# A graph network's first block: two edge layers rewritten as one software pipeline

## The chip, the cores and the metric

The kernel runs on one core of a Trainium2 chip. Five engines work side by side, each on its own instruction queue, and meet at semaphores: PE (matrix products and transposes, into PSUM), DVE (vector arithmetic), ACT (activations, copies, and issue of stores), POOL (here above all the issue of indirect loads) and SP (issue of other transfers). The metric is the device time of one execution in microseconds (us), from the first to the last work of the core; lower is better. The kernel before takes 9082.07 us, the median of three runs (9075.61 to 9082.17).

## The reference, cut to what matters

Four graph layers work on 100,000 nodes of 64 features with 25,000 edges, each behind a residual and a layer norm. The first is a U-net of six blocks of two message-passing layers, with a top-k selection of nodes after blocks 0 and 1. The change lies in block 0, which is this:

```
def mp_block(bi, x, src, dst, ew, emask, n_nodes):
    for l in range(N_MP):
        msg = jnp.where(emask[:, None], ew[:, None] * x[src], 0.0)
        agg = jax.ops.segment_sum(msg, dst, num_segments=n_nodes)
        h = jnp.concatenate([x, agg], axis=-1)
        h = jax.nn.relu(h @ W1[bi, l] + b1[bi, l])
        h = h @ W2[bi, l] + b2[bi, l]
        x = x + h
    return (x, ew)
...
score = jax.nn.relu(x @ w / jnp.linalg.norm(w))
topv, perm = jax.lax.top_k(score, k)
```

Each layer gathers rows by source, adds them up by destination, and runs two small matrix products with a residual. The score of every node then decides which half is kept.

## The kernel before, in words

Most nodes have no incoming edge: their aggregate is zero, and they are "dense" chunks, which block 0 works off earlier. The 25,000 edges, sorted by destination, are 49 chunks of 512 columns (`ECH`), held in SBUF as X: features are partitions and edges are columns, the first 64 partitions for the edge's source and the last 64 for its destination. A loop of 7 bodies (`BODIES`) with 7 chunks each (`UN`) works off one layer.

A layer (numbered 0 and 1 within block 0) does this for each chunk:

- POOL, `gather` (L389), issues four indirect loads of 128 rows each from a table of sums in device memory, the aggregate at each edge's source, after copying their indices into a ring of seven (L380). SP, `own_rows` (L394), loads the chunk's own rows of that table.
- PE, `turn` (L404), waits for both loads and transposes them into the PSUM bank pGA; ACT, `layer_act_0` (L437), copies pGA into sGA.
- PE, `layer_pe_1` (L422, L423): first product, from X and sGA into pH. ACT, `layer_act_1` (L443): bias and ReLU into sH. PE, `layer_pe_2` (L431): second product, into pY. DVE, `layer_dve` (L448): bias and residual, added into X.
- Layer 0 only: the sums that layer 1 will gather. SP, `sums_sp` (L294), loads a row of keep flags; DVE, `sums_dve` (L328), runs a scan along the edges; PE, `sums_pe` (L348), transposes it into pA; ACT, `sums_act` (L359, L366), copies it out and stores it to the table.
- Layer 1 only: the scores. PE, `edge_scores_pe` (L610), multiplies the updated X by the pooling vector, into two rows of pY again; ACT, `edge_scores_act` (L616, L618), copies and stores them.

sGA, pH, sH, pY and pA exist once each. Between layers everything meets: POOL starts layer 1 when the whole table of layer 0 is stored, and the selection starts when every score is stored.

The order on each engine is written out in `body`. With `first` set, PE's order for a chunk u is: score of u-1, first product of u, turn of u+1, second product of u, sums of u-1; the first turn of a body stands alone ahead of it, and the last sums or score alone behind it. So the second product of a chunk stands just behind the first product of the same chunk, with the ReLU of ACT between them, and the next first product stands behind the score, which needs the residual of DVE. SP's order is fixed too: own rows of a chunk, then its keep row, and the keep row of chunk c waits (L226) until the scan of chunk c-2 is done.

`pipeline` (L690 to L714) is a helper that other stages use: it takes stages of a lag and a function, and at step s calls each function for chunk s minus its lag; the first two bodies and the last one are unrolled, a loop covers the rest.

Of the kernel before, what the change touches and what calls it, by code (L numbers as in the profile page):

```python
# [41 lines left out]
BODIES = ECH // UN  # L42
# [18 lines left out]
def build(nc, x, src, dst, edge_attr, edge_weight, w1, b1, w2, b2, pool_w, r_w1, r_b1, r_w2, r_b2, out):  # L61
    with ExitStack() as ctx:
# [288 lines left out]
        def sums_act(act, p, kk, u, table, func=ACT.Copy, factor=None):  # L351
            S = p["S"]
            if p["masked"]:
                factor = KEPT2
            j = S * ECH + kk * UN + u
            act.wait_ge(tab_out[u], 16 * (S * BODIES + kk))
            act.wait_ge(a_turned, j + 3)
            if factor is None:
                nc.scalar.activation(SAT[:, u, :, :].rearrange("p t f -> p (t f)"), pA[:, 0:TPC * C], func).then_inc(a_copied, 1)  # L359
            else:  # L360
                for t in range(TPC):
                    ins = nc.scalar.activation(SAT[:, u, t, :], pA[:, t * C:(t + 1) * C], func,  # L362
                                               scale=factor[:, bass.ds((kk * UN + u) * TPC + t, 1)])
                ins.then_inc(a_copied, 1)
            act.wait_ge(a_copied, j + 1)
            act.dma_start(table[cols(kk, u), :].rearrange("(t p) f -> p t f", p=P), SAT[:, u, :, :]).then_inc(tab_out[u], 16)  # L366
# [386 lines left out]
        def edge_bodies(eng, f):  # L753
            with eng.Fori(0, BODIES) as kk:
                for u in range(UN):
                    f(kk, u)
# [1 line left out]
        block = ctx.enter_context(nc.Block())  # L758


        def unet(eng, summed, layer_start, body, top_k, bars, settle=None):

            def layers(b, fused, first=False, scored=False):
                for m in range(2):
                    layer_start(b, m)
                    with eng.Fori(0, BODIES) as kk:  # L770
                        body(b, m, kk, fused[m], first, scored)
            for b in range(2):
                summed(2 * b)
                layers(b, (True, False), first=b == 0, scored=True)
                if settle is not None:
                    settle(b)
                barrier(eng, bars + 2 * b)
                top_k(b)
                barrier(eng, bars + 2 * b + 1)
            summed(4)  # L780
            with eng.Fori(2, BLOCKS - 1) as b:
                layers(b, (True, True))
            layers(BLOCKS - 1, (True, False))
# [334 lines left out]
        def _(act):  # L1118
# [26 lines left out]
            def body(b, m, kk, fused, first, scored):  # L1145
# [15 lines left out]
                for u in range(UN + 1):  # L1161
# [11 lines left out]
                    if u > 0:  # L1173
# [4 lines left out]
                        if scored and not first:  # L1178
                            dense_scores_act(act, b, m, kk, u - 1)

            def layer_start(b, m):
                hold(act, w_in, weights_count(b, m))

            def settle(n):
# [1 line left out]
                    hold(act, dx_out[u], 32 * BODIES * (n + 1))  # L1186
                hold(act, sc_out, 16 * DCH * (n + 1))
                hold(act, se_out, 16 * ECH * (n + 1))
            unet(act, lambda S: edge_bodies(act, lambda kk, u: sums_act(act, sums(S), kk, u, TAB[0])), layer_start, body, lambda n: None, 4, settle)
            barrier(act, 8)  # L1190
            edge_norm("act", act, Q_RES1, summed=lambda kk, u: sums_act(act, sums(S_L1A), kk, u, TAB[0], ACT.Relu))
            barrier(act, 9)
# [58 lines left out]
        def _(pe):  # L1251
# [60 lines left out]
            ins.then_inc(from_pe, 1)  # L1312
            barrier(pe, 3)

            def layer_start(b, m):
                hold(pe, w_in, weights_count(b, m))

# [49 lines left out]
            def top_k(n):  # L1367
# [9 lines left out]
                if n == 1:  # L1377
# [3 lines left out]
                        ins = nc.tensor.transpose(pY[:, half * DCH:(half + 1) * DCH], BLK[5][:, NODES + half * P:NODES + (half + 1) * P],  # L1381
                                                  IDENT[0:DCH, 0:DCH])
                    ins.then_inc(from_pe, 1)
            unet(pe, lambda S: edge_bodies(pe, lambda kk, u: sums_pe(pe, sums(S), kk, u)), layer_start, body, top_k, 4)
            barrier(pe, 8)
            edge_norm("pe", pe, Q_RES1, summed=lambda kk, u: sums_pe(pe, sums(S_L1A), kk, u))
            barrier(pe, 9)
# [49 lines left out]
        def _(v):  # L1437
# [152 lines left out]
            v.sem_inc(to_sp, 1)  # L1590
            barrier(v, 3)

            def layer_start(b, m):
                hold(v, w_in, weights_count(b, m))

# [98 lines left out]
                link(tt(F_, M_, S_, ALU.mult))  # L1694
                v.sem_inc(to_sp, 1)

            unet(v, lambda S: sums_dve_alone(v, sums(S)), layer_start, body, top_k, 4)
            barrier(v, 8)


# [69 lines left out]
```

## Time and profile before

| what | value |
|---|---|
| median of three runs | 9082.07 us |
| profiled execution, own time | 9079.7 us |
| its span, first to last instruction | 9077.7 us |
| PE busy | 73% of the span |
| DVE, POOL | 50%, 49% |
| ACT | 34% |

The profiled execution lies 2.4 us below the median. Block 0's two edge layers take 1264.6 to about 1880 us of the span, some 7%. Busy shares of the whole span say little about them, since other stages have other limits; the windows, waits and timelines of those 615 us are what to read. The two relation layers of a later graph layer, at 7500 to 8040 us, gather with the same instructions.

### The profile page before, as it was taken

The numbers are of one execution on the slowest core, as the hardware profiler recorded it, in microseconds if no ns is written. First come the engines' busy times: TensorE is split into PE (matmuls) and PEld (weight loads), VectorE is DVE, ScalarE is ACT, GpSimd is POOL, SyncE is SP. The second block draws the span as 40 slices with busy tenths as digits, with TensorE's granted clock in tenths as the row PEclk, the third lists the DMA queues.
The fourth block names the chain that finished last, engine by engine and source line by source line (L and its number), as shares of the span: only waits on it lengthen the run. The fifth ranks groups of instructions, "written<-read, shape, count | busy, mean of one in ns | idle before, by whom it ended". The sixth has DMA issues, their size and how long they took to land.

```text
span 9077.7 us, 126984 instructions
## 1 busy us (share of the span) xinstructions
PE 6665.0 (73%) x23020; PEld 3305.0 (36%) x23020; DVE 4567.5 (50%) x7132; ACT 3095.2 (34%) x6766; POOL 4449.0 (49%) x5110
## 2 busy tenths in 40 slices
PE   5677757734999516999999999988853467766973
PEld 1222223212333213444444444433441353345752
DVE  6632343156543476667557666754362362036652
ACT  0033322202434202444444444443330244335751
POOL 0177747702544104554646555575517277732556
PEclk9899978966999757999999999999965579987985
DMA  0144433206654106455445444543232544344541
GB/s 21 45 136 136 131 96 78 45 10 170 164 144 118 58 18 157 106 127 131 109 106 143 117 109 121 137 110 94 70 88 64 126 126 133 104 122 147 180 123 41
DMA packets 1469558, 967.25 MB, mean 107 GB/s; under 512 B 1042925, under 2 KB 1170519, under 8 KB 1469185
## 3 DMA queue, kind: packets, MB, share of 16 engines
q1 hardware_dynamic: 792472, 560.64, 22.2%
q10 hardware_dynamic: 551498, 270.96, 10.2%
q0 software_dynamic: 125440, 134.09, 8.0%
q8 instruction: 43, 0.70, 0.0%
q14 instruction: 105, 0.85, 0.0%
HBM read 680.27 MB, written 292.73 MB: 107 GB/s over the span
## 4 chain that ended last, share of the span: by engine, by line
PE 49%; issue 16%; POOL 16%; DVE 8%; ACT 3%; DMA 2%; SPq 2%; ACTq 2%; DVEq 1%; POOLq 1%
POOL SCR L389 12%; PE pH L422 6%; PE pY L431 5%; PE pH L423 5%; PE pDY L569 4%; PE pDH L558 4%; PE pSE L569 3%; PE pSC L558 2%; PE pGA L404 2%; PE pA L348 2%; DVE SA L328 2%; POOL LKR L389 2%; POOL out L1110 1%; PE pY L610 1%; PE pDH L478 1%
## 5 line engine op out<-in xcount | busy, mean ns | idle before, releaser
L389 POOL DMA_INDIRECT SCR<-sums,IST x2744 | 2816.9, 1027 | 878.1 <-issue 643.2
L380 POOL COPY IST<-SUMI 128x4 int32 x784 | 219.0, 279 | 2469.4 <-DMA sums<-SAT 1488.6
L348 PE MATMUL pA<-IDENT,SA 64*128 64x64 f32 x3528 | 468.1, 265 | 600.7 <-DVE SA L328 405.6
L577 DVE SCALAR_TENSOR_TENSOR SCR<-pDY,SCR 128x512 f32<-128x512 f32 x448 | 336.4, 751 | 967.7 <-PE pDY L569 966.2
L437 ACT ACTIVATE sGA<-pGA 128x512 f32<-128x512 f32 x588 | 350.8, 597 | 1231.3 <-PE pGA L404 1089.4
L404 PE MATMUL pGA<-IDENT,SCR 128*128 128x128 f32 x2940 | 493.4, 295 | 363.1 <-DMA SCR<-sums,IST 244.9
L448 DVE SCALAR_TENSOR_TENSOR X<-pY,WED,X 128x512 f32 x588 | 440.5, 749 | 546.9 <-PE pY L431 546.7
L422 PE MATMUL pH<-X,WED 128*128 x1176 | 641.0, 627 | 65.0 <-ACT sGA L437 64.9
L348 PEld LDWEIGHTS pA<-IDENT,SA 64*128 64x128 f32 x3528 | 341.7, 165 | 913.2 <-issue 913.2
L404 PEld LDWEIGHTS pGA<-IDENT,SCR 128*128 128x128 f32 x2940 | 381.9, 151 | 721.4 <-issue 718.4
L431 PE MATMUL pY<-sH,WED 128*128 128x512 f32 x1176 | 623.3, 612 | 28.4 <-ACT sH L443 28.4
L423 PE MATMUL pH<-sGA,WED 128*128 128x512 f32 x1176 | 612.6, 603 | 0.0
L443 ACT ACTIVATE sH<-pH,WED 128x512 f32<-128x512 f32 x588 | 404.2, 687 | 571.6 <-PE pH L423 571.6
L328 DVE TENSOR_TENSOR_SCAN SA<-SCR,SA,X 64x512 f32<-64x512 bf16 x343 | 437.3, 1275 | 288.0 <-ACT X L1211 223.9
L328 DVE TENSOR_TENSOR_SCAN SA<-SK,SA,ZT 64x512 f32<-64x512 bf16 x392 | 500.0, 1276 | 87.7 <-DVE ZT L320 86.2
L497 DVE SCALAR_TENSOR_TENSOR SCR<-pDY,WDD,SCR 128x512 f32<-128x512 f32 x196 | 147.2, 751 | 777.6 <-PE pDY L486 777.6
L558 PE MATMUL pDH<-SCR 128*128 128x512 f32 x896 | 503.1, 644 | 38.7 <-DVE SCR L552 37.3
L359 ACT ACTIVATE SAT<-pA 128x256 f32<-128x256 f32 x343 | 130.6, 381 | 1092.1 <-PE pA L348 1092.0
L569 PE MATMUL pDY<-sDH,SCR 128*128 128x512 f32 x896 | 467.4, 603 | 45.5 <-ACT sDH L564 45.4
L389 POOL DMA_INDIRECT SCR<-sums_and_attrs,IST x392 | 383.3, 978 | 117.5 <-issue 92.2
L389 POOL DMA_INDIRECT SCR<-in_x,IST x392 | 371.3, 947 | 123.3 <-issue 117.0
L564 ACT ACTIVATE sDH<-pDH,SCR 128x512 f32<-128x512 f32 x448 | 307.6, 687 | 273.2 <-ACT SAT L362 210.9
(276 smaller groups left out, 12024.5 us busy)
## 6 DMA issues: line engine op xcount, KB each, us to landing
SCR<-edge_factors SPq DMA_DIRECT2D x980, 128.0 KB
SCR<-dense_and_x_cols SPq DMA_DIRECT2D x394, 256.0 KB, 2.8
dense_and_x_cols<-SCR ACTq DMA_DIRECT2D x392, 256.0 KB, 2.9
sums<-SAT ACTq DMA_DIRECT2D x735, 128.0 KB, 2.7
SCR<-sums SPq DMA_DIRECT2D x735, 128.0 KB
SCR<-dense_factors SPq DMA_DIRECT2D x396, 128.0 KB, 3.3
SCR<-sums,IST POOLq DMA_INDIRECT x2744
SK<-keep_row SPq DMA_DIRECT2D x539, 64.0 KB
```

Of the source, the lines that this page charges most:

```text
L328: nc.vector.tensor_tensor_scan(SA[0:C, SLOT[u], :], factors(p, u)[0][0:C, :], data, SA[0:C, SLOT[u - 1], COLS - 1:COLS], ALU.mult, ALU.add ...
L348: ins = nc.tensor.transpose(pA[:, t * C:(t + 1) * C], SA[0:C, SLOT[u], t * P:(t + 1) * P], IDENT[0:C, 0:C])
L389: pool.indirect_dma_start(dest(u, t), None, table, bass.IndirectOffsetOnAxis(IST[:, u, n, t:t + 1], 0)).then_inc(rows_in[u], 16)
L404: ins = nc.tensor.transpose(pGA[:, t * P:(t + 1) * P], GA[:, u, t, :, :].rearrange("p g f -> p (g f)"), IDENT[:, :])
L422: nc.tensor.matmul(pH[:, :], WE[:, 0, :], X[:, cols(kk, u)], start=True, stop=False)
L423: nc.tensor.matmul(pH[:, :], WE[:, 1, :], sGA[:, :], start=False, stop=True).then_inc(eh_ready, 1)
L431: nc.tensor.matmul(pY[:, :], WE[:, 2, :], sH[:, :], start=True, stop=True).then_inc(ey_ready, 1)
L437: nc.scalar.activation(sGA[:, :], pGA[:, :], ACT.Copy).then_inc(pga_free, 1)
L443: nc.scalar.activation(sH[:, :], pH[:, :], ACT.Relu, bias=BE[:, 0:1]).then_inc(eh_relu, 1)
L448: nc.vector.scalar_tensor_tensor(out=X[:, cols(kk, u)], in0=pY[:, :], scalar=BE[:, 1:2], in1=X[:, cols(kk, u)], op0=ALU.add, op1=ALU.add). ...
L558: nc.tensor.matmul(PDH[h][:, :], CW[:, s, 0:P], CX[:, h, :], start=True, stop=True).then_inc(dh_ready[h], 1)
L569: nc.tensor.matmul(PDY[h][:, :], CW[:, s, P:2 * P], SDH[h][:, :], start=True, stop=True).then_inc(dy_ready[h], 1)
```

## The change

`unet` gets one more argument, `lagged`, given by PE, ACT and DVE. For block 0 their loop over bodies becomes a `pipeline` over all 49 chunks. On PE a step s now runs: score of chunk s-3 (layer 1), first product of s-1, second product of s-2, turn of s, sums of s-3 (layer 0). ACT runs the score copy of s-3, the ReLU of s-1, the copy of s into sGA, and the table store of s-3. DVE runs residual and scan of s-2. SP and POOL keep their loops, instruction for instruction.

```diff
             def layers(b, fused, first=False, scored=False):
                 for m in range(2):
                     layer_start(b, m)
+                    if first and lagged is not None:
+                        pipeline(eng, BODIES, *lagged(m))
+                        continue
                     with eng.Fori(0, BODIES) as kk:
                         body(b, m, kk, fused[m], first, scored)
...
+            def lagged(m):
+
+                behind = [(3, lambda kk, u, c: edge_scores_act(act, 0, kk, u))] if m else []
+                summed = [] if m else [(3, lambda kk, u, c: sums_act(act, sums_behind(0, 0), kk, u, TAB[1]))]
+                return behind + [(1, lambda kk, u, c: layer_act_1(act, m, kk, u)), (0, lambda kk, u, c: layer_act_0(act, m, kk, u))] + summed
...
+            def lagged(m):
+
+                behind = [(3, lambda kk, u, c: edge_scores_pe(pe, 0, kk, u))] if m else []
+                summed = [] if m else [(3, lambda kk, u, c: sums_pe(pe, sums_behind(0, 0), kk, u))]
+                return behind + [(1, lambda kk, u, c: layer_pe_1(pe, m, kk, u)),
+                                 (2, lambda kk, u, c: layer_pe_2(pe, m, kk, u, 0 if m else None)),
+                                 (0, lambda kk, u, c: turn(pe, m + 1, kk, u))] + summed
...
+            def lagged(m):
+
+                def update(kk, u, c):
+                    layer_dve(v, m, kk, u)
+                    if m == 0:
+                        sums_dve(v, sums_behind(0, 0), kk, u, updated=(x_updated, 0))
+                return [(2, update)]
```

The order of instructions on PE, layer 1, inside the loop, before. A row that is not a product (REGISTER_ALU, ISA) only carries the wait written behind it; rows_in and own_in are the two loads, pga_read is sGA copied, eh_relu is the ReLU done, x_updated the residual done, se_copied the score copied.

```order
L404 MATMUL pGA<-IDENT,SCR 128x128 [waits rows_in2,own_in2,pga_read]
L404 MATMUL pGA<-IDENT,SCR 128x128 x3
L429 REGISTER_ALU [waits se_copied]
L431 MATMUL pY<-sH,WED 128x512 [waits x_updated,eh_relu]
L610 MATMUL pY<-X,PW 2x512 [waits x_updated]
L420 REGISTER_ALU
L422 ISA [waits eh_relu,pga_read]
L422 MATMUL pH<-X,WED 128x512
L423 MATMUL pH<-sGA,WED 128x512
L404 MATMUL pGA<-IDENT,SCR 128x128 [waits rows_in3,own_in3,pga_read]
```

And the same place in the loop now:

```order
L610 MATMUL pY<-X,PW 2x512 [waits x_updated]
L420 REGISTER_ALU
L421 REGISTER_ALU [waits pga_read]
L422 ISA [waits eh_relu]
L422 MATMUL pH<-X,WED 128x512
L423 MATMUL pH<-sGA,WED 128x512
L431 MATMUL pY<-sH,WED 128x512 [waits x_updated,eh_relu,se_copied]
L404 MATMUL pGA<-IDENT,SCR 128x128 [waits rows_in2,own_in2,pga_read]
L404 MATMUL pGA<-IDENT,SCR 128x128 x3
```

The second product (L431) has moved from behind the turn to ahead of it, where it belongs to an older chunk than the first product before it, and its score (L610) now follows behind the turn.

PE, layer 0, before, one chunk and the turn after it (scanned is the scan done, a_copied the earlier sums copied out):

```order
L431 MATMUL pY<-sH,WED 128x512 [waits x_updated,eh_relu]
L345 REGISTER_ALU
L348 MATMUL pA<-IDENT,SA 128x64 [waits scanned,a_copied]
L348 MATMUL pA<-IDENT,SA 128x64 x3
L420 REGISTER_ALU
L422 ISA [waits eh_relu,pga_read]
L422 MATMUL pH<-X,WED 128x512
L423 MATMUL pH<-sGA,WED 128x512
L404 MATMUL pGA<-IDENT,SCR 128x128 [waits rows_in4,own_in4,pga_read]
```

And now, one step (of the unrolled last body; the loop has the same order):

```order
L422 MATMUL pH<-X,WED 128x512 [waits eh_relu,pga_read]
L423 MATMUL pH<-sGA,WED 128x512
L431 MATMUL pY<-sH,WED 128x512 [waits x_updated,eh_relu]
L404 MATMUL pGA<-IDENT,SCR 128x128 [waits rows_in5,own_in5,pga_read]
L404 MATMUL pGA<-IDENT,SCR 128x128 x3
L348 MATMUL pA<-IDENT,SA 128x64 [waits scanned,a_copied]
L348 MATMUL pA<-IDENT,SA 128x64 x3
```

The second product has come ahead of the turn here too, and the sums behind the turn are two chunks further back than the product in front of it.

## Rows read from the trace of the kernel before

**Rows 1.** Windows: us, busy PE PEld DVE ACT POOL, PEclk, DMA; both layers, two stretches.
```profile
1264.60:1552.80 288.20, 210.54 (x686) 95.02 (x686) 99.44 (x98) 80.36 (x147) 215.18 (x245) 0.88 0.37 79
1552.80:1880.00 327.20, 233.34 (x588) 81.57 (x588) 36.80 (x49) 87.43 (x147) 195.67 (x245) 0.94 0.19 41
1284.00:1305.00 21.00, 15.00 (x56) 6.62 (x56) 8.10 (x8) 6.68 (x12) 16.33 (x20) 1.00 0.42 89
1312.00:1320.00 8.00, 6.66 (x18) 3.18 (x16) 0.00 (x0) 2.27 (x4) 6.45 (x9) 0.57 0.32 70
```

**Rows 2.** Chain of waits of 1264 to 1885 us: its shares by line.
```profile
by line: POOL SCR L389 25.5%; issue 17.7%; PE pY L431 9.5%; PE pH L422 9.1%; PE pY L610 8.3%; PE pH L423 7.5%; DVE X L448 6.1%; ACT sH L443 5.3%; POOL IST L380 2.4%; DMA SCR<-sums,IST 2.2%; DMA SCR<-bulk_keep 1.2%; PE pGA L404 1.0%; ACT sGA
```

**Rows 3.** Timeline, layer 1's steady cycle: start us, us, engine, line, op, [idle before <-releaser].
```profile
1807.64 1.12 PE L431 MATMUL pY<-sH,WED 128*128 128x512 f32 x2 [0.34 <-ACT sH L443]
1808.92 0.75 DVE L448 SCALAR_TENSOR_TENSOR X<-pY,WED,X 128x512 f32 x1 [5.14 <-PE pY L431]
1809.82 1.02 PE L610 MATMUL pY<-X,PW 128*2 x2 [1.05 <-DVE X L448]
1810.76 1.12 PE L422 MATMUL pH<-X,WED 128*128 x2
1812.59 0.60 PE L404 MATMUL pGA<-IDENT,SCR 128*128 128x128 f32 x4
```

**Rows 4.** Timeline of POOL: end of layer 0's gathers, first and last of layer 1.
```profile
1537.89 0.94 POOL L389 DMA_INDIRECT SCR<-sums,IST  x1 [0.30 <-issue]
1552.80 0.18 POOL L380 COPY IST<-SUMI 128x4 int32 x1 [13.97 <-DMA sums<-SAT]
...
1825.80 0.94 POOL L389 DMA_INDIRECT SCR<-sums,IST  x1 [0.31 <-issue]
```

**Rows 5.** Timeline: last turn of each layer, layer 0's last scan, SP's first selection load.
```profile
1540.82 0.63 PE L404 MATMUL pGA<-IDENT,SCR 128*128 128x128 f32 x4 [1.14 <-DMA SCR<-sums,IST]
1547.61 1.28 DVE L328 TENSOR_TENSOR_SCAN SA<-SK,SA,X 64x512 f32<-64x512 bf16 x1 [0.19 <-DVE X L448]
...
1865.54 0.60 PE L404 MATMUL pGA<-IDENT,SCR 128*128 128x128 f32 x4
1877.85 0.37 SPq L949 DMA_DIRECT2D SCR<-dense_scores  x1
```

**Rows 6.** Timeline of POOL: gathers without scans (second relation layer), first and last instruction.
```profile
7784.08 0.18 POOL L380 COPY IST<-SUMI 128x4 int32 x1 [14.93 <-DMA sums_and_attrs<-SAT]
...
8038.07 0.94 POOL L389 DMA_INDIRECT SCR<-sums_and_attrs,IST  x1 [0.30 <-issue]
```

**Rows 7.** Timeline of POOL: gathers with one scan per chunk, pipelined (first relation layer).
```profile
7498.12 0.18 POOL L380 COPY IST<-SUMI 128x4 int32 x1 [26.68 <-DMA sums_and_attrs<-SAT]
...
7768.20 0.95 POOL L389 DMA_INDIRECT SCR<-sums_and_attrs,IST  x1 [0.30 <-issue]
```

**Rows 8.** Timeline, layer 0: a scan on DVE and the gather instruction issued under it.
```profile
1325.08 1.28 DVE L328 TENSOR_TENSOR_SCAN SA<-SK,SA,X 64x512 f32<-64x512 bf16 x1 [0.21 <-DVE X L448]
1325.56 1.55 POOL L389 DMA_INDIRECT SCR<-sums,IST  x1 [0.30 <-issue]
```

**Rows 9.** Timeline, layer 0's steady cycle.
```profile
1293.06 0.63 PE L404 MATMUL pGA<-IDENT,SCR 128*128 128x128 f32 x4 [1.56 <-DMA SCR<-sums,IST]
1293.72 0.60 ACT L437 ACTIVATE sGA<-pGA 128x512 f32<-128x512 f32 x1 [1.50 <-PE pGA L404]
1294.69 0.75 DVE L448 SCALAR_TENSOR_TENSOR X<-pY,WED,X 128x512 f32 x1 [3.11 <-PE pY L431]
```

**Rows 10.** Timeline, layer 0: keep row and own rows on SP, and the turn that waited for them.
```profile
1400.57 1.34 DVE L328 TENSOR_TENSOR_SCAN SA<-SK,SA,X 64x512 f32<-64x512 bf16 x1 [0.32 <-DVE X L448]
1402.14 0.48 SPq L294 DMA_DIRECT2D SK<-keep_row  x1
1402.99 0.38 SPq L394 DMA_DIRECT2D SCR<-sums  x1
1405.51 0.63 PE L404 MATMUL pGA<-IDENT,SCR 128*128 128x128 f32 x4 [0.23 <-DMA SCR<-sums]
```

More of the change, by code:

```diff
@@ L758, in build, with unet @@
         block = ctx.enter_context(nc.Block())
-        def unet(eng, summed, layer_start, body, top_k, bars, settle=None):
+        def unet(eng, summed, layer_start, body, top_k, bars, settle=None, lagged=None):
             def layers(b, fused, first=False, scored=False):
@@ L1188, in settle @@
                 hold(act, se_out, 16 * ECH * (n + 1))
-            unet(act, lambda S: edge_bodies(act, lambda kk, u: sums_act(act, sums(S), kk, u, TAB[0])), layer_start, body, lambda n: None, 4, settle)
+            unet(act, lambda S: edge_bodies(act, lambda kk, u: sums_act(act, sums(S), kk, u, TAB[0])), layer_start, body, lambda n: None, 4, settle, lagged)
             barrier(act, 8)
@@ L1383, in top_k @@
                     ins.then_inc(from_pe, 1)
-            unet(pe, lambda S: edge_bodies(pe, lambda kk, u: sums_pe(pe, sums(S), kk, u)), layer_start, body, top_k, 4)
+            unet(pe, lambda S: edge_bodies(pe, lambda kk, u: sums_pe(pe, sums(S), kk, u)), layer_start, body, top_k, 4, lagged=lagged)
             barrier(pe, 8)
@@ L1695, in top_k @@
                 v.sem_inc(to_sp, 1)
-            unet(v, lambda S: sums_dve_alone(v, sums(S)), layer_start, body, top_k, 4)
+            unet(v, lambda S: sums_dve_alone(v, sums(S)), layer_start, body, top_k, 4, lagged=lagged)
             barrier(v, 8)
```

## The prediction, made before the changed kernel ran

> **What bounds the two layers now.** First I cut the run into windows, to find the stages that the change touches: layer 0 takes 288.2 us and layer 1 about 325 [rows 1]. The reader is to see that neither PE nor POOL is busy all the time in either. The chain of waits over both then shows two things at once, the gathers of POOL (L389, 25.5%) and a ring of PE, DVE and ACT work (L431, L422, L610, L423, L448, L443) [rows 2]. Timelines tell which belongs to which layer.
>
> Layer 1 is bound by its order. A chunk takes 5.89 us (DVE's residual sits idle 5.14 and works 0.75), and the ring goes: second product, residual 1.28 later, score 0.90 after that, first product 0.94 later, 1.83 to the end of its PE time at the turn; then PE waits for the ReLU, and the second product comes 0.94 after the turn began [rows 3]. POOL runs ahead until its ring of seven is full. It issues its last gather at 1825.8 (0.94 long, so done at 1826.7), yet the last turn is at 1865.5 and the selection's first load at 1877.85 [rows 4, 5].
>
> Layer 0 is bound by POOL. Its turn waits for the gathered rows in the steady cycle (1.56 us idle, released by the indirect load) [rows 9], and from the window's start to POOL's last gather it takes 1538.8 - 1264.6 = 274.2 us, 5.60 per chunk; 14.0 us of tail follow before POOL starts layer 1 [rows 1, 4].
>
> How fast POOL can go is shown by two later stages with the same four loads per chunk. With no scan beside it, it does 49 chunks in 8039.0 - 7784.1 = 254.9 us, 5.20 per chunk [rows 6]. With one scan per chunk, in a pipeline with lags, it needs 7769.15 - 7498.1 = 271.0 us, 5.53 per chunk [rows 7]. The difference is the scan: a gather instruction that starts 0.48 us after a scan takes 1.55 us and not 0.94, and ends 0.75 behind the scan's end [rows 8].
>
> **Layer 1, part by part.** No instruction of the steady cycle is added or removed; a chunk still has its turn, two products and score. What goes is PE's wait for the ReLU: the second product of s-2 finds a ReLU done a step earlier. What stays of the ring, since the score of a chunk must follow its residual and the next first product follows the score in PE's order, is 1.28 + 0.90 + 0.94 + 1.83 = 4.95 us per chunk [rows 3]. That is under POOL's 5.20, so POOL becomes the bound, by a margin of only 0.25. PE's own work in a step is 0.60 (turn) + 0.94 + 1.83 + 1.12 = 4.49 [rows 3]. SP has only own rows to load here and waits for turns seven chunks back.
>
> So POOL starts at 1552.8 as now, ends 254.9 later at 1807.7, and the last turn comes 1.99 after that, as layer 0 shows (1540.82 against 1538.83) [rows 4, 5, 6]: 1809.7 in place of 1865.5, a gain of 55.8 us.
>
> The tail is paid back a little. Now the first load of the selection comes 12.3 us after the last turn [rows 5], of which the ring's parts make 9.95 up to the end of the last score (0.94 + 1.28 + 0.90 + 0.94 for chunk 47, 1.83 + 0.94 + 1.28 + 0.90 + 0.94 for chunk 48 [rows 3]); 2.4 are left for its copy and store. After the change the first product of chunk 48 starts at about 1.6, behind a score, and ends at 3.4; the second product of chunk 47 follows, and its residual and score end at 6.5. Only when that score is copied, at some 7.3 (an estimate: the 0.60 of a copy of pGA [rows 9] and a handover), may the last second product start; 1.28 + 0.90 + 0.94 + 2.4 more make 12.9. **Cost 0.6.**
>
> **Layer 0.** POOL stays the bound, so the question is how the scans fall on its gathers. The row nearest to the new form is the pipelined stage with one scan per chunk, 271.0 us, which I take; that is 3.2 less than 274.2 [rows 1, 4, 7]. Bounds: 254.9 if no scan ever held a gather [rows 6], and 254.9 + 49 x 1.28 = 317.6 if every scan held one for its whole length [rows 6, 8].
>
> A new wait has to be ruled out. The keep row of chunk c waits on SP for the scan of c-2, and the own rows of c+1 are queued behind it; the lag moves that scan to a later place. Counted from turn c: sGA is ready at 1.26 [rows 9], the first product ends at 1.26 + 0.15 (a handover, as from residual to score) + 1.83 = 3.24 [rows 3], the second product of c-1 follows, its residual starts 1.28 later and takes 0.75, and its scan, 0.21 after it, ends at 6.76 [rows 3, 8]. From a scan's end to the turn fed by the own rows behind it is 1405.51 - 1401.91 = 3.60 [rows 10]. Turn c+2 can then come at 10.36, or 5.18 per chunk: under 5.53, by 0.35. It nearly touches, but doesn't bind.
>
> In the tail, the second product of the last chunk but one now waits behind the first product of the last one, and the residuals and scans of both queue up on DVE. From the last turn to POOL's start of layer 1 it is 12.0 us now, 3.9 of them from the end of the last scan (1548.9) on [rows 4, 5]. After: the scan of chunk 47 ends at 6.8 as worked out above, residual and scan of chunk 48 take another 0.75 + 0.21 + 1.28 and a handover, to 9.1; with 3.9 that is 13.0. **Cost 1.0.**
>
> The unrolled bodies add code to three engines but no work. I add nothing for it in layer 0, since the stage that I took its time from unrolls in the same way and its 271.0 us hold whatever that costs; in layer 1 POOL's lead of up to seven chunks hides a few us on PE, and without that cover they would be lost once.
>
> **The sum.** -55.8 + 0.6 - 3.2 + 1.0 = -57.4 against the profiled execution's own 9079.7 us, 2.4 under the median of the runs: **9022 us**.
>
> **The rule that speaks against it.** In the trace a scan on DVE holds a gather's issue to about the scan's end [rows 8]. The Trainium skill, page "SBUF — State Buffer", section "Who interferes with whom", has it that a DVE instruction with two SBUF inputs and a GpSimd instruction that reads SBUF shut each other out, the later one for the whole of the first. The row agrees with that; which of the two loses depends on where the lag puts the scans, and this is the third rival below.
>
> **The rivals.**
>
> 1. *PE's order still binds layer 1.* The margin of 4.95 against 5.20 is small. With half a microsecond more per step in handovers it would be 5.45: from its first turn at about 1560.6 (POOL's start, one chunk of 5.2, 1.99 to land and the start of the loop), 48 steps end at 1822, a gain of 43 and not 56. That gives **9035**. For it: everything in layer 1 hangs on one pY, shared by product and score. Against it: all parts of 4.95 are start-to-start times, handovers included. Chance 0.20.
>
> 2. *The slower side: PE's clock.* At the start of a body, after an idle PE, the granted clock is 0.57 of full, near its lower level of 1.2 GHz; inside bodies it is 1.00, the full 2.4 GHz, in spite of 1.5 us of wait before each turn [rows 1, 9]. If the new even rhythm, with a wait in every step, let it stay at the lower level, a step of layer 1 would be 2 x 4.49 = 9.0 us and one of layer 0 (0.63 + 0.4 for the sums, an estimate from the turn's four transposes, + 1.83 + 1.12) x 2 = 8.0: the last turns come 128 and 115 us later, together **9320**. It decides as soon as the wait per step is long enough for the clock to fall. Against it: the wait shrinks, to 0.7 us in layer 1 and 1.5 in layer 0. Chance 0.02.
>
> 3. *Scans fall on the gathers in every chunk of layer 0.* Scan and gather are tied to each other by the turn, so a bad phase would repeat. At 317.6 us layer 0 loses 43.4 and not wins 3.2: 9022 + 46.6 = **9069**, no measurable change. Against it: the two stages that show scans lose 0.33 to 0.40 per chunk, not 1.28. Chance 0.06.
>
> 4. *The gain goes nowhere,* since something else starts the selection: about **9080**. Against it: its first load comes 12.3 us after the last turn, with the last score and its store in between [rows 5]. Chance 0.02.
>
> **How the numbers follow.** My forecast has 0.70. About 0.2% (18 us) can be told from no change. Forecast and first rival are faster: 0.90, and 0.01 for a third rival that falls only on some chunks; third and fourth are the same: 0.07; the second is slower: 0.02. The range: at best layer 0 also runs at 254.9, 16 less than taken, 9006, and a little for the medians; at worst half a scan is lost per chunk (254.9 + 31.4, 15 more) and the first rival takes half its 13, some 9045. I give 9004 to 9048, which holds rival 1 and leaves out the others.
>
> **What would show it.** Layer 1's turns 5.2 us apart with POOL never waiting for a turn; its last turn near 1807 to 1810; PE's granted clock near 1.0 in both layers; layer 0's gathers in 255 to 285 us, with turns released by indirect loads and not by own rows; tails of 12 to 13 us; everything after the selection merely earlier. It is wrong if layer 1's turns are 5.4 us or more apart, if SP's own rows release layer 0's turns, or if the gather's mean length in layer 0 grows.

## The result, and the profile after

The changed kernel took 9017.42 us on the median (9007.07 to 9027.12), the kernel before 9078.97 beside it: a ratio of 0.9932, 95% interval [0.9919, 0.9944], a gain of 61.6 us. Forecast were 9022 us and a gain of 57.4. The profiled execution of the changed kernel took 9007.07 us, with a span of 9005.3. Lines up to L769 kept their numbers; below, they moved by three or more.

The windows of the two layers come first (columns as in [rows 1]):

```profile
1263.07:1553.95 290.88, 204.84 (x686) 94.83 (x686) 99.67 (x98) 75.58 (x147) 213.87 (x245) 0.92 0.37 78
1553.95:1823.77 269.82, 216.10 (x588) 77.44 (x588) 36.78 (x49) 91.53 (x147) 195.91 (x245) 0.98 0.22 49
```

Layer 0 takes 290.9 us where it took 288.2, and layer 1, up to the selection's first load, 269.8 where it took 325.05 (1877.85 - 1552.80, [rows 4, 5]). The granted clock rose from 0.88 to 0.92 and from 0.94 to 0.98. The chain of waits over both layers, its shares by line:

```profile
by line: POOL SCR L389 48.3%; issue 29.5%; PE pH L422 3.4%; POOL IST L380 3.1%; PE pH L423 2.9%; PE pY L431 2.8%; PE pGA L404 1.5%; DMA SCR<-bulk_keep 1.5%; ACT sGA L437 1.5%; DMA SCR<-sums,IST 1.4%; POOLq L380 0.8%; DVE SA L328 0.7%; DVE X
```

POOL's gathers went from 25.5% to 48.3%, and the ring of PE, DVE and ACT [rows 2] has all but left the chain. The timeline of a steady step of layer 1 shows why:

```profile
1795.66 0.63 PE L404 MATMUL pGA<-IDENT,SCR 128*128 128x128 f32 x4 [0.81 <-DMA SCR<-sums,IST]
1796.21 1.02 PE L610 MATMUL pY<-X,PW 128*2 128x512 f32 x2
1797.16 1.12 PE L422 MATMUL pH<-X,WED 128*128 128x512 f32 x2
1798.98 1.02 PE L431 MATMUL pY<-sH,WED 128*128 128x512 f32 x2
1800.04 0.75 DVE L448 SCALAR_TENSOR_TENSOR X<-pY,WED,X 128x512 f32<-128x512 f32 x1 [4.41 <-PE pY L431]
1800.75 0.63 PE L404 MATMUL pGA<-IDENT,SCR 128*128 128x128 f32 x4 [0.74 <-DMA SCR<-sums,IST]
```

These turns are 5.09 us apart (5.89 before, [rows 3]), and each waits 0.7 to 0.8 us for its gathers: POOL is the bound now. The products take 1.02 to 1.12 us in both kernels, so a faster clock is not what shortened this step.

The steady step is only part of layer 1's gain. In the old order a body ended with the residual and score of its last chunk, and the next body's first turn stood behind them on PE. Here are the last turn of a body and the first of the next one, before and then after:

```profile
1685.10 0.60 PE L404 MATMUL pGA<-IDENT,SCR 128*128 128x128 f32 x4
1695.56 1.12 PE L404 MATMUL pGA<-IDENT,SCR 128*128 128x128 f32 x4
```

```profile
1665.19 0.63 PE L404 MATMUL pGA<-IDENT,SCR 128*128 128x128 f32 x4 [0.67 <-DMA SCR<-sums,IST]
1671.17 0.63 PE L404 MATMUL pGA<-IDENT,SCR 128*128 128x128 f32 x4 [1.40 <-DMA SCR<-sums,IST]
```

Layer 1 has six such borders between its seven bodies. From turn to turn a border took 10.2 us on the mean before and takes 6.0 now; the 42 gaps inside bodies fell from 5.80 to 5.10 us on the mean. So of the 54.8 us by which the way from the first turn to the last got shorter (305.0 to 250.2), the borders give 25.5 and the inside of the bodies 29.3. The clock has its part at the borders: before, PE waited 0.34 to 1.06 us ahead of four of the products between the two turns shown, and the granted clock was 0.55 from 1695 to 1702 us, near its 1.2 GHz level; now it is 1.00 from 1565 to 1810 us.

The next fence is POOL's timeline, the end of layer 0's gathers, the start of layer 1, and layer 1's last gather, as in [rows 4]; the one after it has the ends of both layers on DVE, SP and PE, as in [rows 5, 10].

```profile
1534.98 0.95 POOL L389 DMA_INDIRECT SCR<-sums,IST  x1 [0.30 <-DMA sums<-SAT]
1553.95 0.18 POOL L380 COPY IST<-SUMI 128x4 int32 x1 [18.02 <-DMA sums<-SAT]
...
1808.95 0.94 POOL L389 DMA_INDIRECT SCR<-sums,IST  x1 [0.30 <-issue]
```

```profile
1537.11 1.28 DVE L328 TENSOR_TENSOR_SCAN SA<-SK,SA,X 64x512 f32<-64x512 bf16 x1
1538.62 0.49 SPq L294 DMA_DIRECT2D SK<-keep_row  x1
1539.41 0.38 SPq L394 DMA_DIRECT2D SCR<-sums  x1
1541.88 0.63 PE L404 MATMUL pGA<-IDENT,SCR 128*128 128x128 f32 x4 [1.43 <-issue]
1548.90 1.28 DVE L328 TENSOR_TENSOR_SCAN SA<-SK,SA,X 64x512 f32<-64x512 bf16 x1
...
1811.65 0.63 PE L404 MATMUL pGA<-IDENT,SCR 128*128 128x128 f32 x4 [1.53 <-DMA SCR<-sums,IST]
1823.77 0.37 SPq L952 DMA_DIRECT2D SCR<-dense_scores  x1
```

Layer 1's gathers take 1809.89 - 1553.95 = 255.9 us, the last turn is 1.76 behind them, and the first load of the selection (L952 now) 12.1 behind that. In layer 0 the last gather ends at 1535.93, but the last turn comes only at 1541.88. Between them the reader sees a scan that ends at 1538.39, the keep row that had waited for it, the own rows queued behind that, and 2.47 us on, the turn. The tail to layer 1 is 18.02, against 13.97 before.

PE's waits ahead of a turn, by what released them (us in total, times, longest us): three rows of layer 0, up to 1540 us, and the only one of layer 1.

```profile
PE pGA L404 <- DMA SCR<-sums,IST: 34.2, 19, 10.7
PE pGA L404 <- DMA SCR<-sums: 16.8, 11, 2.1
PE pGA L404 <- issue: 9.3, 8, 1.8
...
PE pGA L404 <- DMA SCR<-sums,IST: 50.0, 48, 10.5
```

In layer 0, 11 turns waited for own rows (3 before, for 1.0 us in all), and 8 more on "issue", where the profile shows no releaser; the last turn, at 1541.88, is a ninth of these, and its gathers had long been issued. Last, POOL's groups in layer 0, before and then after (busy us, mean ns of one):

```profile
L389 POOL DMA_INDIRECT SCR<-sums,IST x196 | 198.9, 1015 | 58.8 <-issue 45.3 <-POOL IST L380 12.6 <-PE pGA L404 0.9
L380 POOL COPY IST<-SUMI 128x4 int32 x49 | 16.3, 334 | 109.7 <-DMA sums<-SAT 109.5
```

```profile
L389 POOL DMA_INDIRECT SCR<-sums,IST x196 | 203.5, 1038 | 58.8 <-issue 45.9 <-POOL IST L380 12.6 <-DMA sums<-SAT 0.3
L380 POOL COPY IST<-SUMI 128x4 int32 x49 | 10.4, 213 | 108.5 <-DMA sums<-SAT 108.3
```

The gather's instruction grew from 1015 to 1038 ns (196 x 23 ns = 4.5 us lost), and the index copy shrank from 334 to 213 (49 x 121 ns = 5.9 us won): what the scans hold has moved from copies to gathers, and hardly become less. 29 of the 196 gathers took over 1.05 us, where it was 21 before. One scan and its gather after the change, to be set beside [rows 8]:

```profile
1439.32 1.28 DVE L328 TENSOR_TENSOR_SCAN SA<-SK,SA,X 64x512 f32<-64x512 bf16 x1 [0.32 <-DVE X L448]
1439.78 1.58 POOL L389 DMA_INDIRECT SCR<-sums,IST  x1 [0.30 <-issue]
```

### The profile page after: what moved, and what is told of

It reads as the page before. It is cut to its first block, busy times and chain, and to the rows that moved or that the text cites. A ratio compares the mean times of both kernels' runs of the same rounds, so it can differ in the third digit from the quotient of the medians.

```text
span 9005.3 us, 126472 instructions
## 1 busy us (share of the span) xinstructions
PE 6640.0 (74%) x23020; PEld 3297.0 (37%) x23020; DVE 4568.3 (51%) x7132; ACT 3090.1 (34%) x6766; POOL 4448.2 (49%) x5110
## 4 chain that ended last, share of the span: by engine, by line
PE 50%; issue 16%; POOL 14%; DVE 9%; ACT 4%; SPq 2%; DMA 2%; ACTq 2%; POOLq 1%; DVEq 1%
POOL SCR L389 11%; PE pH L422 5%; PE pH L423 5%; PE pY L431 5%; PE pDY L569 4%; PE pDH L558 4%; PE pSE L569 3%; PE pGA L404 3%; PE pSC L558 3%; PE pA L348 2%; DVE SA L328 2%; PE pDY L486 2%; PE pSE L486 2%; PE pSE L598 1%; PE pDH L478 1%
## 5 line engine op out<-in xcount | busy, mean ns | idle before, releaser
L448 DVE SCALAR_TENSOR_TENSOR X<-pY,WED,X 128x512 f32 (+1 forms) x588 | 440.1, 749 | 501.1 <-PE pY L431 500.9
L422 PE MATMUL pH<-X,WED 128*128 (+1 forms) x1176 | 635.8, 623 | 71.0 <-ACT sGA L437 71.0
L431 PE MATMUL pY<-sH,WED 128*128 128x512 f32 x1176 | 614.5, 604 | 1.2 <-ACT QT L616 0.7
L564 ACT ACTIVATE sDH<-pDH,SCR 128x512 f32<-128x512 f32 x448 | 307.6, 687 | 272.9 <-ACT SAT L362 211.2
```

What stands on the lines that cost most here:

```text
L422: nc.tensor.matmul(pH[:, :], WE[:, 0, :], X[:, cols(kk, u)], start=True, stop=False)
L431: nc.tensor.matmul(pY[:, :], WE[:, 2, :], sH[:, :], start=True, stop=True).then_inc(ey_ready, 1)
L448: nc.vector.scalar_tensor_tensor(out=X[:, cols(kk, u)], in0=pY[:, :], scalar=BE[:, 1:2], in1=X[:, cols(kk, u)], op0=ALU.add, op1=ALU.add). ...
```

## The experiments

**Theory A**, formed from these views: all of the gain is in layer 1, where POOL became the bound. Layer 0 is POOL's too, slowed by scans, so a better order gains nothing there, and its end got longer. Its rivals: layer 0's term is right but hidden by scatter; SP's order costs layer 0 its gain; and, since the profiled execution also won 18.3 us behind the selection's load (9077.7 - 1877.85 = 7199.9 before, 9005.3 - 1823.77 = 7181.5 after), the gain is partly somewhere else.

All profiles of the study in one table, in us. "Gathers" run from POOL's first copy of layer 0 to the end of the last gather, "tail" from there to the first copy of layer 1, "layer 1" from that copy to SP's first selection load, "behind" from there to the span's end.

| kernel | gathers | tail | layer 0 | layer 1 | behind |
|---|---|---|---|---|---|
| before | 274.2 | 14.0 | 288.2 | 325.1 | 7199.9 |
| e10_before_again | 276.3 | 14.2 | 290.6 | 324.1 | 7194.9 |
| e12_before_peeled | 276.0 | 13.9 | 290.0 | 323.5 | 7184.8 |
| changed | 272.9 | 18.0 | 290.9 | 269.8 | 7181.5 |
| e7_changed_again | 276.6 | 14.3 | 290.9 | 269.8 | 7185.2 |
| e1_layer1_only | 273.5 | 14.0 | 287.5 | 269.9 | 7184.3 |
| e2_layer0_only | 276.7 | 16.1 | 292.7 | 326.4 | 7192.6 |
| e11_layer0_again | 275.6 | 16.1 | 291.6 | 322.1 | 7181.9 |
| e3_own_rows_lead | 275.8 | 15.2 | 291.0 | 269.8 | 7195.4 |
| e4_score_twice | 275.7 | 19.9 | 295.6 | 294.7 | 7189.0 |
| e5_short_scan | 255.1 | 13.7 | 268.7 | 269.8 | 7190.4 |
| e9_short_scan_old_layer0 | 255.3 | 12.8 | 268.1 | 269.8 | 7186.4 |
| e6_scan_from_psum | 255.0 | 15.4 | 270.4 | 269.8 | 7188.9 |
| e8_psum_old_sp | 303.2 | 55.6 | 358.8 | 269.8 | 7182.3 |

**One layer alone.** e1_layer1_only keeps layer 0's old body, e2_layer0_only (with `m == 0`) layer 1's.

```diff
-                    if first and lagged is not None:
+                    if first and m == 1 and lagged is not None:
```

> Layer 0 keeps its old body, layer 1 runs as the pipeline. Theory A (read from the profile of the changed kernel): all of the gain is in layer 1, and layer 0's pipeline cost 2.7 us (its last gather is no sooner, and its tail is longer). Then layer 0 takes 288 us from POOL's first copy to layer 1's first copy, layer 1 takes 270 from there to the selection's first load, and the time is about 2.7 us under the changed kernel's, 9012 to 9018. Theory B (the prediction): layer 0's pipeline is worth 2.2 us, so this kernel is about 2 us slower than the changed kernel, 9018 to 9024.

> Layer 0 runs as the pipeline, layer 1 keeps its old body. Theory A: about 2.7 us slower than the kernel before (9079 to 9085), with layer 0 at 290 to 292 us and a tail of 17 to 18 us behind the last gather's end. Theory B: 2.2 us faster (9075 to 9078), with layer 0 at 286 and a tail of 15.

Measured: 9009.48 us for layer 1 alone, ratio 0.9931 [0.9918, 0.9945], and 9064.05 for layer 0 alone, ratio 0.9988 [0.9979, 0.9997]. By stages theory A is the nearer one: layer 1 alone has 287.5 and 269.9 us, layer 0 alone 292.7 with a tail of 16.1 (17 to 18 expected). By time both theories missed twice. Layer 1 alone came out under either range. Layer 0 alone was 13 us faster than the kernel before on the median, though in its profile (of an execution of 9075.08) neither of its two layers was faster. The gains of the two halves, 68 and 13, also add up to more than the whole change's 62. So something outside the two layers counted; it is taken up below.

**Layer 1's margin.** The score product is issued twice.

```diff
+            if b == 0:
+                nc.tensor.matmul(pY[0:2, :], PW[:, b, :], X[:, cols(kk, u)], start=True, stop=True)
             nc.tensor.matmul(pY[0:2, :], PW[:, b, :], X[:, cols(kk, u)], start=True, stop=True).then_inc(se_ready, 1)
```

> The score product of block 0's layer 1 is issued twice, which adds one product of about 0.9 us to each step of PE. The prediction's sum: PE's ring is 4.95 us against POOL's 5.20, a margin of 0.25, so the step becomes 5.85 and layer 1 grows by some 0.6 a chunk, 28 to 34 us (turns 5.8 to 5.9 apart). Rival D: the margin is the 0.6 to 0.8 us that each turn now waits for its gathers, as the wait's rows show (50.0 us in 48 turns), or more; then layer 1 grows by 0.2 a chunk, 0 to 12 us.

Layer 1 took 294.7 us, 24.9 more. PE's timeline of one step:

```profile
1789.37 0.60 PE L404 MATMUL pGA<-IDENT,SCR 128*128 128x128 f32 x4
1790.59 1.02 PE L611 MATMUL pY<-X,PW 128*2 x2 [0.62 <-DVE X L448]
1791.44 1.02 PE L612 MATMUL pY<-X,PW 128*2 x2
1795.07 0.60 PE L404 MATMUL pGA<-IDENT,SCR 128*128 128x128 f32 x4
```

The step is 5.70 us from turn to turn (5.58 to 5.87 over most of the layer), no turn waits in the steady part, and the score waits 0.62 for the residual. The added product took 0.85, so the changed kernel's own ring is some 4.85 us, against the 4.95 worked out ahead and POOL's 5.2. The growth lies between the two expectations, nearer to the sum's: rival D counted the wait ahead of a turn as slack, but part of it is only passed on to the wait for the residual.

**SP's order.** SP gets a pipeline as well.

```diff
+            def lagged(m):
+                behind = [] if m else [(3, lambda kk, u, c: sums_sp(sp, sums_behind(0, 0), kk, u))]
+                return [(0, lambda kk, u, c: own_rows(sp, m + 1, kk, u, TAB[m], 1))] + behind
...
-            unet(sp, summed_sp, layer_start, body, top_k, 4)
+            unet(sp, summed_sp, layer_start, body, top_k, 4, lagged=lagged)
```

> The changed kernel, with SP in layer 0 as a pipeline too: own rows of chunk s, then the keep row of chunk s-3, so that no own row is queued behind a keep row that waits for a scan two chunks back. Theory A (SP's order releases some of layer 0's turns, and it makes the last turn late): no turn of layer 0 waits for own rows any more, the last turn comes some 2 us behind the last gather's end and not 6, layer 0's tail falls from 18.0 to about 14 us, POOL's part stays at 270 to 275, and the time falls by some 4 us, to 9013 on the median. Rival C (own rows are early enough, and the tail is long because PE runs at its lower clock there): the tail stays at 17 to 18 and the time at 9017.

PE's waits ahead of a turn in layer 0 are down to one row:

```profile
PE pGA L404 <- DMA SCR<-sums,IST: 55.2, 36, 10.6
```

No turn waits for own rows, as theory A had it. The tail is 15.2, against 18.0 in the first profile of the change, where the timeline shows the own rows behind the keep row. But the same kernel's second profile, e7_changed_again, has 14.3 with SP's order as it was, so a long tail comes with that order only at times. POOL needed 275.8 us, 2.9 more than in the first profile, and layer 0 came out at 291.0. The time, 9017.98, ratio 0.9938 [0.9924, 0.9951], did not move, where theory A had 9013; it is the 9017 of rival C, whose tail of 17 to 18 it does not have. The waits were real, and no gain came of taking them away, since POOL sets the pace.

**What holds the gathers.** e5_short_scan scans only the last 64 of a chunk's 512 columns and leaves out the sums of the other 448. e6_scan_from_psum is e3_own_rows_lead with a whole scan that is fed from PSUM.

```diff
+            if isinstance(p["S"], int) and p["S"] == 1:
+                nc.vector.tensor_tensor_scan(SA[0:C, SLOT[u], COLS - 64:COLS], factors(p, u)[0][0:C, COLS - 64:COLS], data[:, COLS - 64:COLS],
+                                             SA[0:C, SLOT[u - 1], COLS - 1:COLS], ALU.mult, ALU.add).then_inc(scanned, 1)
+                return
```

```diff
+            if isinstance(p["S"], int) and p["S"] == 1:
+                v.wait_ge(x_dup, c + 1)
+                data = dup(u)[0:C, :]
...
+        def dup(u):
+            return (pSE, pSC)[SLOT[u] % 2]
+
+        def sums_dup_act(act, kk, u):
+            c = kk * UN + u
+            act.wait_ge(x_updated, c + 1)
+            act.wait_ge(scanned, ECH + c + UN - (0 if u == 0 else 1))
+            nc.scalar.activation(dup(u)[0:C, :], X[0:C, cols(kk, u)], ACT.Copy).then_inc(x_dup, 1)
...
-                return behind + [(1, lambda kk, u, c: layer_act_1(act, m, kk, u)), (0, lambda kk, u, c: layer_act_0(act, m, kk, u))] + summed
+                return behind + [(1, lambda kk, u, c: layer_act_1(act, m, kk, u)), (0, lambda kk, u, c: layer_act_0(act, m, kk, u))] + ([] if m else [(2, lambda kk, u, c: sums_dup_act(act, kk, u))]) + summed
```

> Layer 0's scan runs over the last 64 of a chunk's 512 columns only, so the sums of layer 0 are left out for the rest; everything else of the changed kernel stays, SP's order and every DMA too. Theory A (layer 0's gathers are held by scans, and by nothing else): POOL's part of layer 0 falls from 272.9 to 255 to 259 us, the gather's mean length from 1.04 to 0.95 to 0.97 us, and layer 0 takes 268 to 274 us in place of 290.9. Rival E (the gathers are slow because of the traffic of own rows, keep rows and table stores that layer 1 lacks): POOL's part stays at 268 us or more.

> As e3_own_rows_lead, and in layer 0 ACT copies the 64 rows of the updated chunk into PSUM, and the scan reads them there: one of its two inputs comes from PSUM, as in the residual, beside which no gather was held. Theory A: gathers are no longer held, POOL's part of layer 0 is 255 to 260 us, the tail 15 to 17, layer 0 takes 271 to 276, and the time is 14 to 19 us under that of e3_own_rows_lead: 8999 to 9004. Rival F (a scan holds the gathers wherever its second input lies): POOL's part stays at 270 to 277 and the time within 4 us of e3_own_rows_lead's 9018, above it rather than under it for the added copy.

Theory A holds for the gathers in both. POOL's groups of layer 0, with the short scan:

```profile
L393 POOL DMA_INDIRECT SCR<-sums,IST x196 | 186.5, 952 | 58.8 <-issue 45.9 <-POOL IST L384 12.6 <-PE pGA L408 0.3
L384 POOL COPY IST<-SUMI 128x4 int32 x49 | 9.5, 195 | 109.2 <-DMA sums<-SAT 109.0
```

And with a whole scan that reads PSUM:

```profile
L402 POOL DMA_INDIRECT SCR<-sums,IST x196 | 186.4, 951 | 58.8 <-issue 46.2 <-POOL IST L393 12.6
L393 POOL COPY IST<-SUMI 128x4 int32 x49 | 9.5, 194 | 109.8 <-DMA sums<-SAT 109.5
```

Both have gathers of 951 or 952 ns, copies of 195, and 255 us in all, the pace of a stage without scans [rows 6]. A scan of e6_scan_from_psum and the gather issued under it:

```profile
1432.84 1.27 DVE L332 TENSOR_TENSOR_SCAN SA<-SK,SA,pSE 64x512 f32<-64x512 bf16 x1 [1.13 <-ACT pSE L345]
1433.05 0.94 POOL L402 DMA_INDIRECT SCR<-sums,IST  x1 [0.30 <-issue]
```

The gather starts 0.21 us into the scan and takes its 0.94; in the changed kernel, those that started 0.20 and 0.22 into a scan took 1.83 and 1.85, and the one shown above, at 0.46, took 1.58. Nor is it a matter of where the scans fall: in e6_scan_from_psum 33 gathers started 0.1 to 1.0 us into a scan, and none of them took more than 0.98, where 31 gathers of e3_own_rows_lead took 1.07 to 1.94. So it isn't a scan as such that holds a gather's issue, nor the transfers beside it, but a scan with two inputs in SBUF. The Trainium skill, page "SBUF — State Buffer", section "Who interferes with whom", has it that a DVE instruction with at most one SBUF input, outside the two-port modes, uses its own ports and leaves GpSimd alone; this pair of rows agrees with that.

e6_scan_from_psum took 8992.09 us, ratio 0.9904 [0.9889, 0.9919]: 26 under e3_own_rows_lead, of which layer 0 gives 20.6. That is more than theory A's 14 to 19; between the two profiles another 6.5 us lie behind the selection's load, in stages that the edit doesn't touch. It is the fastest full version of the study.

**SP's order, without the held gathers.** e8_psum_old_sp is e6_scan_from_psum without the diff on SP.

> As e6_scan_from_psum, but SP keeps the changed kernel's order (own rows and keep row of each chunk in one loop), so own rows are again queued behind a keep row that waits for the scan two chunks back. Theory A: from a turn to the turn fed by the own rows two chunks on, the prediction had 10.36 us; the copy into PSUM puts the scan about 1.0 later, 11.4 for two chunks or 5.7 a chunk, over POOL's 5.20. POOL, up to seven chunks ahead, still ends its gathers at 255 to 262 us, but the turns fall behind, each released by own rows, and layer 0 takes 285 to 295 us in place of 270.4. Rival H (the chain on SP never sets layer 0's pace): turns wait for gathers as in e6_scan_from_psum and layer 0 takes 268 to 274 us.

Layer 0 took 358.8 us (9077.33 in all), far beyond both expectations. One turn of its loop, on all engines:

```profile
1510.65 0.63 PE L417 MATMUL pGA<-IDENT,SCR 128*128 128x128 f32 x4 [2.67 <-issue]
1511.32 0.60 ACT L450 ACTIVATE sGA<-pGA 128x512 f32<-128x512 f32 x1 [2.54 <-PE pGA L417]
1511.81 0.58 ACT L345 ACTIVATE pSE<-X 64x512 f32 x1
1512.70 1.27 DVE L332 TENSOR_TENSOR_SCAN SA<-SK,SA,pSE 64x512 f32<-64x512 bf16 x1 [3.82 <-ACT pSE L345]
1514.20 0.49 SPq L295 DMA_DIRECT2D SK<-keep_row  x1
1515.43 0.38 SPq L407 DMA_DIRECT2D SCR<-sums  x1
1518.23 0.63 PE L417 MATMUL pGA<-IDENT,SCR 128*128 128x128 f32 x4 [3.24 <-DMA SCR<-sums]
```

From turn to turn 7.58 us: sGA, then on ACT the copy queued behind it, the scan, the keep row, the own rows, and 2.80 later the next turn. The copy of chunk s-2 stands behind sGA of chunk s, which needs turn s; so the loop closes within one chunk, and not two as theory A had it. SP's queue sets layer 0's pace once it is in such a ring. How near the changed kernel itself was to it this run doesn't tell.

**Does layer 0's pipeline pay once the scans are out of the way?** e9_short_scan_old_layer0 joins the edits of e1_layer1_only and e5_short_scan.

> Layer 0's old body with the short scan of e5_short_scan (sums left out for 448 of a chunk's 512 columns), layer 1 as the pipeline. It asks whether layer 0's pipeline would be worth something once no scan holds a gather. Theory A: no. In the old body the turn waited 1.5 us of each 5.3 for its gathers, so its ring is some 4 us and POOL's 5.20 binds with either order; POOL's part is 255 to 258 us, the tail 12 to 14, layer 0 takes 267 to 271, as in e5_short_scan (268.7). Rival I: the old order, no longer hidden behind slow gathers, shows: layer 0 takes 275 us or more.

268.1 us against 268.7: theory A. Either order keeps up with POOL. In the kernel before, too, a border between two bodies of layer 0 took 9.2 to 9.8 us from turn to turn, but POOL issued its gathers on through it (it waited 0.9 us in all for turns), and the turns inside the bodies followed 5.07 us apart on the mean, under POOL's 5.60.

**What lies outside.** e7_changed_again and e10_before_again are the two kernels once more, e11_layer0_again is e2_layer0_only.

> The changed kernel once more, for the scatter of what it does not touch. Theory A: layer 0 again takes 289 to 296 us and layer 1 up to the selection's first load 269 to 271; the stretch from the first layer of block 1 to the end, the same code in all kernels, takes anything from 6874 to 6892 us as in the five profiles so far, so the median is 9010 to 9021. Rival G (the change itself shortens later stages by some 18 us, as the first profile of it had it): that stretch takes 6872 to 6877 again, and the median is 9005 to 9012.

> The kernel before once more, for its stages behind the selection. In its first profile they took 6891.6 us from the start of block 1 to the end, in the eight profiles of kernels with an edited layer 0 or 1 they took 6874 to 6888. Theory A (scatter): any value of 6874 to 6892, and the six late layers from 3508 us on take 2407 to 2416 us. Rival J (the kernel before runs later stages slower, though their code is the same): 6888 to 6895, with the six late layers at 2414 to 2417 us.

> e2_layer0_only once more: its 11 executions had a median of 9064, its profile showed one of 9075, with layer 0 at 292.7 us. Theory A (layer 0's pipeline gives nothing; what the median gained lies in stages behind the selection, as their scatter or a shift common to the edited kernels): layer 0 takes 289 to 296 us, layer 1 up to the selection's first load 324 to 327, and what is under 9075 is found behind that load, at 7181 to 7190 us and not 7192.6. Theory B (the pipeline does help, and the profile caught an unlucky one): layer 0 takes 276 to 286 us.

e7_changed_again: 9016.19, ratio 0.9928 [0.9914, 0.9942], layer 0 again 290.9 us, layer 1 again 269.8, and 6878.4 from block 1 on (theory A; rival G's bounds end at 6877). e10_before_again: from block 1 on 6884.8 us, within theory A's bounds and under rival J's; its six late layers, at 2414.3, fit both. e11_layer0_again: layer 0 at 291.6, behind 7181.9, and so 9062.07 in all (theory A; layer 1, at 322.1, was 2 us under its bounds). In short, the stages behind the selection scatter by some 14 us, but they also seem to run faster in the edited kernels than in the kernel before (7199.9 and 7194.9), with one exception, the 7195.4 of e3_own_rows_lead. What the edited ones share is longer code on PE, ACT and DVE. e12_before_peeled tests that alone:

```diff
+                    if first and eng in (nc.tensor, nc.vector, nc.scalar):
+                        body(b, m, 0, fused[m], first, scored)
-                    with eng.Fori(0, BODIES) as kk:
+                    with eng.Fori(1 if first and eng in (nc.tensor, nc.vector, nc.scalar) else 0, BODIES) as kk:
                         body(b, m, kk, fused[m], first, scored)
```

> The kernel before, with the first of the seven bodies of block 0's two layers unrolled ahead of the loop on PE, ACT and DVE: the order of the work stays, only the code of those three engines grows, so that all later code lies elsewhere, as in every edited kernel so far. Theory K (the some 10 us that edited kernels win behind the selection come from where that code lies, not from the pipeline): layers 0 and 1 take 287 to 291 and 322 to 326 us as before, the stretch behind the selection's first load 7181 to 7192 us with the six late layers at 2407 to 2412, and the median is 9062 to 9072. Rival L (the new order does it, or scatter): that stretch stays at 7194 to 7200 with the six late layers at 2414 to 2416, and the median at 9074 to 9082.

Measured: 9061.30, 0.7 under theory K's bounds, ratio 0.9986 [0.9977, 0.9995], with layers 0 and 1 as before and 7184.8 behind: theory K. The six layers of blocks 2 to 4 lie between two copies of POOL, here in e10_before_again and then in e12_before_peeled:

```profile
3508.98 0.18 POOL L380 COPY IST<-SUMI 128x4 int32 x1 [498.85 <-DMA sums<-SAT]
...
5923.26 0.18 POOL L380 COPY IST<-SUMI 128x4 int32 x1 [63.72 <-DMA sums<-SAT]
```

```profile
3501.24 0.18 POOL L380 COPY IST<-SUMI 128x4 int32 x1 [494.43 <-DMA sums<-SAT]
...
5912.30 0.18 POOL L380 COPY IST<-SUMI 128x4 int32 x1 [63.55 <-DMA sums<-SAT]
```

5923.26 - 3508.98 = 2414.3 us against 5912.30 - 3501.24 = 2411.1. In the two profiles of the kernel before these layers took 2414.3 and 2415.5, in the twelve of edited kernels 2407.7 to 2411.5, with not one in between. So 13 us by the ratio (5 to 21 by its interval; the medians, 9077.08 and 9061.30, lie 16 apart) come from code that only got longer, without any new order. Whether its place or its length does it, and by what mechanism, stays open.

## Why the prediction was right, and where it wasn't

The total fell within the range, 4.6 us from the forecast, but so near by luck: two misses of opposite sign, 5.4 too little in layer 0 and 9.6 too much elsewhere, partly cancelled (both worked out below).

- **Layer 1: right in its bound and its size, but with half of the cause named.** -55.8 and +0.6 were forecast, together -55.2; measured 325.05 - 269.82 = 55.2. POOL became the bound and the ring of 4.95 is some 4.85, so the margin that the first rival doubted is about 0.35. That the sum fits to 0.1 us is luck, though: POOL needed 255.9 us (254.9 forecast), the last turn came 1.76 behind (1.99), the tail was 12.1 (12.9; with 12.3 before, the cost of 0.6 didn't come). And "What goes is PE's wait for the ReLU" tells only of the steps inside a body, which gave 29.3 us. It doesn't name the 25.5 of the six borders as a gain. They were in the forecast all the same, since it compared the last turn's place before, 1865.5, with one worked out from POOL's pace.
- **Layer 0: wrong in sign.** -3.2 and +1.0 were forecast. The profiles gave +2.7; by the means of the table, the old order has 289.1 us (288.2, 290.6, 290.0, 287.5) and the new one under the changed kernel's SP order 292.3 (290.9, 290.9, 292.7, 291.6, 295.6), +3.2. By the same means POOL's part went from 275.0 to 275.5 and the tail from 14.0 to 16.9, so the tail has most of the loss. The first step that failed is "The row nearest to the new form is the pipelined stage with one scan per chunk, 271.0 us, which I take": POOL's part was 272.9 and 276.6 in the changed kernel, since scans fell on gathers more often (29 and 26 gathers over 1.05 us, 21 and 24 in the two profiles of the kernel before; 1038 ns on the mean, where that stage has 196.8 us for 196, 1004 ns). The index copies were held less, so POOL lost next to nothing against the old order, but it did not win 3.2. This is the third rival's mechanism at a small price.
- The second is the new wait that was to be ruled out, "It nearly touches, but doesn't bind": own rows did release turns in layer 0, 11 times by name, and in one profile of two they made the last turn 4 us late, so that the tail was 18.0 and not 15.0. e3_own_rows_lead shows that the total lost nothing measurable by it. Released by own rows, and a longer mean gather, are two of the prediction's own three signs of being wrong, and both came.
- **"Everything after the selection merely earlier": wrong.** The rest became faster too. Of the 61.6 us, 55.2 are layer 1's, layer 0 takes 3.2 back, and 9.6 are left for stages that the change doesn't touch; e12_before_peeled gets a gain of that kind with no pipeline at all. The step was "The unrolled bodies add code to three engines but no work", which was weighed for the two layers alone and put at nothing for the stages behind them.
- **The rivals.** PE's order doesn't bind layer 1 (turns inside a body 5.10 apart on the mean); the clock rose, to 0.92 and 0.98; the gain did reach the selection.

## What to carry to other kernels

Work out the ring of each engine order and the pace of the bound beneath it, as start-to-start times: that gave layer 1's new time, and a doubled instruction then measures the margin. Look at the ends of a loop's body too, and not only at its steady step: here they held 25 of 55 us. A pipeline pays only where the order binds; where an engine is held by another one's operands, moving an operand (here into PSUM, for 0.58 us of ACT per chunk) gave 20 us that no order gave, once SP's order let it (270.4 us against 358.8). And compare a restructured kernel with one whose code merely got longer, before a few tenths of a per cent are put down to the structure.

## What the runs showed of the hardware

- A `tensor_tensor_scan` of 64 x 512 takes 1.27 us from SBUF or PSUM alike, but only with both inputs in SBUF does it hold POOL. In the changed kernel a gather that started 0.12, 0.46 or 0.88 us into such a scan took 1.91, 1.58 or 1.15 us, and so ended some 0.75 behind the scan, while those that started within its first 0.09 us took 0.94 to 0.97. The index copies took 334 ns on the mean beside the scans of the kernel before, and 195 without.
- The pace of four indirect loads and a copy of their indices, with nothing in the way, hardly varies: 254.9 to 256.1 us for 49 chunks wherever nothing held POOL, in layer 1's pipeline, in layer 0 with the short scan or the one from PSUM, and in [rows 6].
- Unrolling one body of two loops, with the same work in the same order, changed the time of later, unedited stages by some 13 us in 9077.
